# The output projection's first weight panel, split by VectorE at the end of the attention into the room of the turned queries

## The diff under test

VectorE, and no longer ScalarE and VectorE in project_twice, makes both parts of panel 0. It does so at the end of the attention's block, after its last copies and ahead of the last head's total, inverse and output. The parts are written into the room of `q_t`, which therefore lives as long as the kernel; the ring's half for even panels is that room too, so no other is reserved for it.

```diff
@@ class WeightPanels @@
-    def __init__(self, chip, ctx, tag, sources, to=None, stage=None):
+    def __init__(self, chip, ctx, tag, sources, to=None, stage=None, first_ring=None):
...
-        ring = {j: [chip.sb(ctx, f"{tag}_ring{q}{j}", [P, KD, HALF], F16) for q in range(2)]
-                for j in sorted({n % 2 for n in range(len(sources)) if self.in_ring[n]})}
-        self.parts = [to[n] if n in to else [r[:] for r in ring[n % 2]] for n in range(len(sources))]
+        ring = {j: [chip.sb(ctx, f"{tag}_ring{q}{j}", [P, KD, HALF], F16)[:] for q in range(2)]
+                for j in sorted({n % 2 for n in range(len(sources)) if self.in_ring[n]}) if j or not self.first_ring}
+        if self.first_ring:
+            ring[0] = self.first_ring
+        self.parts = [to[n] if n in to else ring[n % 2] for n in range(len(sources))]
...
+    def first(self, dve):
+        hi, lo = self.first_ring
+        dve.wait_ge(self.loaded[0], 16)
+        self.nc.vector.tensor_scalar(hi, self.stage[0], W_SCALE, None, ALU.mult).then_inc(self.hi_ready, 1)
+        dve.wait_ge(self.hi_ready, 1)
+        self.nc.vector.scalar_tensor_tensor(out=lo, in0=self.stage[0], scalar=W_SCALE, in1=hi, op0=ALU.mult,
+                                            op1=ALU.subtract).then_inc(self.lo_ready, 1)
@@ project_twice, ScalarE @@
-            panels.high(act, 0)
             for n in range(4):
                 high_o(n)
             panels.high(act, 1)
@@ project_twice, VectorE @@
-            panels.low(dve, 0)
             for n in range(4):
                 low_o(n)
             panels.low(dve, 1)
@@ attend_quantised, VectorE @@
             each_pair(dve, body)
+            dve.wait_ge(q_ready, 2 * HEADS)
+            panels.first(dve)
             total_sum(HEADS - 1, 1)
             inverse(HEADS - 1, 1)
             output(HEADS - 1, 1)
@@ build @@
+        q_t = chip.sb(whole, "q_t", [P, HEADS, T * P], F16)
+        first_parts = q_t[:].rearrange("p h n -> p (h n)").rearrange("p (q k n) -> p q k n", q=2, n=HALF)
+        panels2.first_ring = [first_parts[:, 0], first_parts[:, 1]]
         with ExitStack() as cross:
-            q_t = chip.sb(cross, "q_t", [P, HEADS, T * P], F16)
```

More of the change, by code:

```diff
@@ L237, in __init__ @@
         self.stage = stage or [chip.sb(ctx, f"{tag}_stage{j}", [P, KD, HALF], F32)[:] for j in range(2)]
-        self.to = dict(to or {})
+        self.to, self.first_ring = dict(to or {}), first_ring
         self.in_ring = [n not in self.to for n in range(len(sources))]
@@ L2498, in build @@
             panels.place(chip, c)
-            q_t = space[:, 4 * D:8 * D].rearrange("p (k n) -> p k n", n=T * P)
+            q_rows = space[:, 4 * D:8 * D].rearrange("p (k n) -> p k n", n=T * P)
             room = {"mag": part_at(0, (2 * D, "p (k n) -> p k n"), I32, n=HALF),
@@ L2527, in build @@
                               lambda n, t: y[n // 2][:, t, cols(n % 2)], rotate_both)
-            attend_causal(chip, y_q, y_k, y_v, mask, o, ident32, q_t, panels, 9, feed,
+            attend_causal(chip, y_q, y_k, y_v, mask, o, ident32, q_rows, panels, 9, feed,
                           (bias[:, 0, :], flat_bcast(a["bo"], D)))
```

## The program it belongs to

```python
# _L0_xattn_ref, its end; x is [4, 128, 1024], 16 heads of 64
attn = jnp.einsum('bhqd,bhkd->bhqk', q, k)
attn = jax.nn.softmax(attn.astype(jnp.float32), axis=-1)
attn = _fq_unsigned(attn, axis=-1)
out = jnp.einsum('bhqk,bhkd->bhqd', attn, v)
out = jnp.transpose(out, (0, 2, 1, 3)).reshape(B, N, C)
return out @ Wp + bp
...
x = x + _L0_xattn_ref(_layernorm(x, axis=-1), ctx_2048, ...)
x = x + _L0_attn_ref(_layernorm(x, axis=-1), ...)
x = x + _L0_ffn_ref(_layernorm(x, axis=-1), ...)
```

## The kernel as it stood

| what | value |
|---|---|
| time, median of 3 runs | 2638.07 us (2636.01 to 2639.39) |
| the profiled execution's own time | 2636.53 us |
| its span in the profile | 2634.7 us |
| TensorE busy over the span | 2422.8 us, 92% |
| VectorE busy over the span | 1918.6 us, 73% |
| ScalarE busy over the span | 1428.9 us, 54% |
| load of panel 0 issued; issue to landing (median of Wp's two) | 1937.20 us; 8.9 us |
| last matmul of the attention ends; first turn (L428) starts | 1954.36 us; 1956.21 us |
| L555, VectorE, 128x1024 float32 to float32 | 0.81 us |
| TensorE busy from 1955.00 to 2139.00 | 175.42 of 184 us |

### Its profile

How to read it: one execution, slowest core, us unless ns; L and a number is a source line. 1 busy time by engine, 2 the same in 40 slices (tenths; PEclk the granted TensorE clock), 3 DMA queues, 4 the chain that set the end, 5 groups by cost and what they waited for, 6 DMA issues and landing times. The chain is left out here.

```text
span 2634.7 us, 44262 instructions
## 1 busy us (share of the span) xinstructions
PE 2422.8 (92%) x15944; PEld 1245.8 (47%) x15944; DVE 1918.6 (73%) x2947; ACT 1428.9 (54%) x2200; POOL 885.3 (34%) x432
## 2 busy tenths in 40 slices
PE   4999999999999999999688888888869999999998
PEld 2444444444444444444255555555544468444444
DVE  7976767767677676766699999999965435666664
ACT  4355455554555545555599999999972135111101
POOL 0323322233222332232267656656630741011100
PEclk9999999999999999999799999999989985999999
DMA  6144444444444445443589999898982241000000
GB/s 264 37 107 108 115 127 104 118 113 119 121 110 114 117 119 126 104 111 104 155 197 207 213 222 204 213 224 200 202 235 87 100 80 31 1 17 16 1 4 33
DMA packets 557783, 321.60 MB, mean 122 GB/s; under 512 B 402016, under 2 KB 533344, under 8 KB 552416
## 3 DMA queue, kind: packets, MB, share of 16 engines
q1 hardware_dynamic: 557664, 319.91, 47.9%
HBM read 149.95 MB, written 69.21 MB: 83 GB/s over the span
## 5 line engine op out<-in xcount | busy, mean ns | idle before, releaser
L1655 DVE TENSOR_SCALAR_CACHE_REDUCE at_sc<-at_score 128x1024 f32<-128x1024 f32 x512 | 597.3, 1220 | 12.6 <-PE at_score L1535 8.0
L1745 ACT ACTIVATE at_sc<-at_sc,at_bias,at_qs 128x4096 uint16<-128x4096 f32 x128 | 486.1, 3798 | 21.3 <-DVE at_bias L1667 20.7
L1305 POOL TENSOR_TENSOR wt_stage<-wt_stage,kv_bias 128x1024 f32<-128x1024 f32 x64 | 173.9, 2718 | 729.9 <-DVE wt_stage L1103 729.9
L1004 ACT ACTIVATE wt_stage<-wt_stage,kv_magic,kv_inv 128x64 f32<-128x64 f32 x1024 | 346.2, 426 | 130.2 <-DVE kv_inv L1131 75.3
L1138 DVE SCALAR_TENSOR_TENSOR wt_stage<-wt_stage,kv_sc 128x1024 f32<-128x1024 f32 x64 | 78.8, 1231 | 257.0 <-ACT wt_stage L1004 257.0
L1535 PE MATMUL at_score<-x,at_q 128*128 128x512 f16 x512 | 160.7, 398 | 68.3 <-DVE at_sc L1655 46.8
L986 ACT ACTIVATE q_t<-q_t 128x512 f16<-128x512 f32 x128 | 79.4, 622 | 233.4 <-PE kv_kz L921 122.5
L1535 PE MATMUL at_score<-wt_stage,at_q 128*128 128x512 f16 x512 | 154.6, 384 | 52.9 <-DVE at_sc L1655 45.3
L1493 POOL TENSOR_TENSOR wt_stage<-wt_stage,at_vi 128x2048 f32<-128x2048 f32 x32 | 145.5, 4546 | 127.5 <-DMA wt_stage<-values 127.5
L921 PE MATMUL kv_ky<-kv_units,q_t 128*128 128x512 f16 x768 | 176.2, 379 | 0.0
L921 PE MATMUL kv_vy<-kv_units,q_t 128*128 128x512 f16 x756 | 173.8, 379 | 0.0
(11 more groups left out here) (296 smaller groups left out, 4600.4 us busy)
## 6 DMA issues: line engine op xcount, KB each, us to landing
kv_rows<-in_ctx SPq DMA_DIRECT2D x64, 512.0 KB, 6.6
values<-wt_stage SPq DMA_DIRECT2D x32, 1024.0 KB, 6.6
keys_turned<-o SPq DMA_DIRECT2D x32, 1024.0 KB, 5.1
wt_stage<-values SPq DMA_DIRECT2D x16, 2048.0 KB, 8.8
wt_stage<-keys_turned SPq DMA_DIRECT2D x32, 512.0 KB, 5.2
x<-keys_turned SPq DMA_DIRECT2D x31, 512.0 KB, 5.1
x<-in_x SPq DMA_DIRECT2D x2, 2048.0 KB, 8.9
kv_units<-in_wq SPq DMA_DIRECT2D x2, 2048.0 KB, 13.2
```

Source lines behind the costliest of these rows:

```text
L1004: last = nc.scalar.activation(key[:, s, cols], key[:, s, cols], ACT.Identity, bias=magic[:], scale=inv[:, h:h + 1])
L1305: nc.gpsimd.tensor_tensor(key[:, s, :], key[:, s, :], bias[:, 0:D], ALU.add).then_inc(key_biased, 1)
L1655: nc.vector.tensor_scalar(sc[n % 2][:, c * SC:(c + 1) * SC], score[pos % 2][:], 1.0, None, ALU.mult, ALU.max, accum_out=part_max[n % 2][:, ...
L1745: nc.scalar.activation(prob[n % 2][e], sc[n % 2][:, e * EC:(e + 1) * EC], ACT.Exp, bias=bias[n % 2][:], scale=qs_pair[j][:, t:t + 1], accu ...
```

## On the chip

The edit hardly moved the run time (-0.29%).

| | before | after |
|---|---|---|
| median of 8 runs | 2636.31 us (2633.92 to 2639.39) | 2629.01 us (2626.14 to 2630.58) |
| profiled execution, its own time | 2636.53 us | 2626.57 us |
| span in the profile | 2634.7 us | 2624.8 us |

The changed kernel is 7.3 us faster: ratio 0.9971, 95% interval 0.9962 to 0.998, which is 5.3 to 10.0 us. The two profiled executions lie 9.9 us apart: that of the kernel before is at its median, that of the changed kernel is the second fastest of eight, 2.4 us under its median.

What follows compares the result with a forecast made beforehand. TensorE was taken as the limit from the projection's first product to the stage's end, after 7.37 us idle behind a ScalarE and VectorE queue. 7.0 + 1.8 - 0.2 = 8.6 us gave 2629.5 us, 8 times in 10 between 2626.5 and 2632.7.

Steps and rivals of the forecast that it cites:

- The 7.0 us of waiting: Projection's start: with both panel instructions out of the queue, the first product starts at about 1958.5, 7.0 us off the path.
- The price at the attention's end: Attention's end: VectorE reaches L1682 at about 1954.5, where it starts today; at worst 0.4 us lost, 0.2 subtracted in the sum.
- the load landed by 1946.5: Attention's end: the panel's load, issued at 1937.2 and taking 8.9 us, has landed by 1946.5.
- VectorE's high part at 2.4 to 3.2 us: Attention's end: the first panel's high part on VectorE, estimated from L555's 0.81 us for 1024 columns.
- The feared outcome: Attention's end: VectorE's two instructions, slowed beside transfers, hold the last output and barrier by 6 us or more, leaving about 2637 us.
- The clock: First product: 8.00 us against 5.26 us for later ones; with hardly a gap the clock may stay up, 1.8 of 2.7 us counted.
- The rest moves with TensorE: After the first product: the rest of the kernel moves with TensorE, with no further term in the sum.
- forecast 1969: Projection: the second panel's parts are ready near 1969, ahead of the third product.
- The sum of 8.6 us: Whole kernel: 7.0 us of waiting plus 1.8 us of clock minus 0.2 us, giving 2629.5 us.

## Afterwards

### Why the prediction was right

**The main cause.** The change makes the kernel 7.3 us faster because it takes a wait of TensorE away. Before it TensorE waited 7.37 us ahead of its first product, for two turned blocks that stood on ScalarE and VectorE behind the two halves of the first panel's split (3.62 and 4.42 us). With the split gone from there, the first product starts 2.64 us behind the first turn of the attention's output and not 9.31: 6.7 us off TensorE's path, against a measured 7.3 us (5.3 to 10.0). With the early split kept and the old one put back as well, the kernel took 2636.35 us against 2636.37 us of the kernel before (ratio 1.0, interval 0.9991 to 1.0009), so it is the queue that counts, neither the buffers' place nor the attention's end. With only the high part moved, the start lay between (5.68 us behind the first turn) and so did the time, 4.0 us under before.

**The 7.0 us of waiting.** The first product was to start 7.0 us earlier; found 6.67. From the first turn to the first product 2.3 us had been counted; it is 2.64.

**The price at the attention's end.** VectorE's two panel instructions were to delay the attention's last output by 0 to 0.4 us, and 0.2 was counted; found 0.19 (2.04 us idle ahead of the first turn, 1.85 without the low part there). That these agree is luck. The forecast had the load landed by 1946.5, where its issue and duration give 1946.1 (1937.2 + 8.9), and put VectorE's high part at 2.4 to 3.2 us, where it took 2.29 us. With 1946.1, 2.29 and 4.43 us and 0.4 us for the small steps VectorE is ready at 1953.2, some 1.2 us before TensorE's last sum ended in the kernel before (1954.36), and the price is nothing. In the changed kernel's profile it was 0.19 us, because there TensorE's last stretch was 2.1 us shorter (below).

For the high part an estimate can be had from the Trainium skill, "VectorE: DVE Perf Modes", section "Side-by-side: where the cycles go for N=2048 bf16": the elements over the elements per cycle, some 158 cycles of overhead, at 0.96 GHz. At two per cycle this estimate is 2.30 us for 4096 columns, and at one per cycle 4.43 us; the trace agrees with both (2.29 us with one source, 4.43 us with two).

**The room there is used up, or nearly.** In the changed kernel's profile the load landed 8.4 us after its issue, VectorE then needed 2.29 + 4.43 + 0.4 us, and the last output started 0.29 us after TensorE's last sum. With the low part made twice, all of the added 4.43 us appeared ahead of the first turn in the trace (6.61 us against 2.04); the time was 2632.26 us, 3.3 us above the changed kernel. The room is not the same in every execution: with the early split kept and the old one put back, VectorE still waited 1.20 us for the last sum in the profile. The feared outcome, VectorE slowed by the transfers until the end is held by 6 us or more, didn't come: they took 2.29 and 4.43 us while the transfers moved 322 GB/s (1946.70 to 1953.50).

**The clock.** Of the 2.7 us by which the first product is slower than the later ones, 1.8 us were counted as a gain. This is the term of the sum that stays unproven. In the profiled executions all of it came: 7.84 us before and 5.19 us after, from the start of the product to the next turns, with the granted clock at 0.50 in the idle stretch before and at 1.00 across the product after. With the old queue kept, but TensorE busy with 52 turns in the gap, the clock was 1.00 and the product took the same 5.19 us, so idle time is what slows it. That agrees with "TensorE: Matmul & The Clock Gate" of the Trainium skill, section "What's actually happening", by which the array runs at half rate until activity releases it. But that kernel's median was only 0.7 us under before (interval 2.9 faster to 1.8 slower), or 1.7 us by the spans of the same executions, and the execution that was profiled was the fastest of its eleven. So the 1.8 us are neither confirmed nor refuted as a term of the median; 6.7 - 0.2 + 0.7 = 7.2 us would meet the measured 7.3, which is a sum that fits and not a proof.

**The rest moves with TensorE.** From the end of the first product to the feed-forward's long product 310.24 us before and 310.20 us after. The second panel was ready at 1968.35 (forecast 1969) and its product came at 1970.31.

**What the two profiles overstate.** They lie 9.9 us apart, 2.6 more than the medians: the changed kernel's profiled execution was 2.4 us under its median. Of the 9.9 us, 0.8 lie ahead of TensorE's last sum. From ScalarE's last exponential to TensorE's last sum it took 9.0 us in the profile before and 6.9 us in the one after, for which no forecast had a term. The change does not decide it: the kernel with the queue as before and TensorE kept busy had 6.7 us there, and the one with the early split and the old one had 9.0 us. In the slower kind the last turns took 1.8 to 1.9 us for 16, in the others 1.06 us. On the other side the last exponential itself ended 1.3 us later in the profile after. What sets it is not shown.

**How near the forecast came.** The sum of 8.6 us was 1.3 us above the medians' difference and inside its interval. The term in doubt is the clock's, as the wait and the price leave 0.8 us of the measured 7.3 for it (7.3 - 6.67 + 0.19), where 1.8 us were counted. That 2629.5 us met 2629.01 us to 0.5 us is in part luck: the first median of the kernel before, of three runs, lay 1.8 us above that of eight, and made up for the sum's excess.

### What to carry to other kernels

Where two stages meet, look at what the first matmul waits for: conversions that need only a finished load shouldn't stand in front of work that depends on the stage before, if an engine idles at the end of that stage and a dead buffer is at hand. Measure the room by the wait of the last instruction that must not move (here VectorE's wait ahead of the attention's last output, 8.68 us for 7.1 us of work behind a load that lands in it), and measure it in more than one execution: in the kernel that only kept TensorE busy, with the same attention, that wait was 6.40 us. What goes above the room comes back, here 3.3 us in the times of 4.4 us added. Take a clock gain seen in one trace as a possibility, see where the profiled execution stands among the timed ones, and check the gain in many runs.

### What the hardware showed beside it

GpSimd and VectorE took turns. GpSimd adds a row to four blocks of x (128x1024 each), alone in 2.36 us; an addition that met VectorE's low part took 6.30 and 6.56 us, 4 us more. Timeline of GpSimd in the kernel before, the first addition, and the last, which met nothing:

```profile
1960.17 6.30 POOL L597 TENSOR_TENSOR x<-x,bias 128x1024 f32<-128x1024 f32 x1 [4.49 <-DMA bias<-in_bp]
...
1975.23 2.36 POOL L597 TENSOR_TENSOR x<-x,bias 128x1024 f32<-128x1024 f32 x1
```

VectorE's low part of the first panel ran from 1959.84 to 1964.26. The addition that began at 1960.17 ended 2.21 us behind that, at 1966.47, so hardly any of its 2.36 us of work was done before VectorE had finished. It works the other way too: the second panel's low part took 6.47 us before and 6.54 us after, against 4.42 us, having begun during an addition. With the low part made twice it began at 1966.36, 0.80 us before the addition then running gave way to the next, and took 5.15 us, 0.73 us more than 4.42:

```profile
1966.36 5.15 DVE L283 SCALAR_TENSOR_TENSOR wt_ring<-wt_stage,wt_ring 128x4096 f16<-128x4096 f32 x1 [2.81 <-ACT wt_ring L267]
...
1967.16 6.56 POOL L608 TENSOR_TENSOR x<-x,bias 128x1024 f32<-128x1024 f32 x1
```

"GPSIMD Engine Reference" of the Trainium skill, section "1. Specifications", says that GpSimd shares its SBUF interfaces with VectorE and contends with VectorE's instructions that have two SBUF inputs; the rows agree. At the attention's end GpSimd had nothing to do from 1927.53 to 1954.30 in the changed kernel, and the early split ran at full speed.
